# The small per-expert tensors of a mixture-of-experts stage are laid behind its large buffers

## The chip, the cores and the metric

The kernel runs on one core of one Trainium2 chip. The metric is the device time of one execution in microseconds, as the median of three runs. The core's engines are TensorE (PE, with its weight load as PEld), VectorE (DVE), ScalarE (ACT), GpSimd (POOL) and SyncE (SP), which issues transfers.

## The reference, cut to what matters

One block over eight images of 512 channels and 32 x 32 pixels: layer norm over channels, attention with eight heads, residual; then layer norm over tokens, an expert layer in which each of 16 experts picks 128 tokens of each image, and a residual.

```python
x = x + attention(_ln_c(x), Wq, bq, Wk, bk, Wv, bv, Wo, bo)
t = _to_tokens(x)                                   # 8 images, 1024 tokens, 512 channels
t = t + _L0_ffn_ref(_ln_t(t), gate_weight, w1, b1, w2, b2)

def _L0_ffn_ref(x, gate_weight, w1, b1, w2, b2):    # E = 16 experts, k = 1024 // 16 * 2 = 128
    logits = jnp.einsum('bsd,de->bse', x, gate_weight)
    affinity = jax.nn.softmax(logits, axis=-1).transpose(0, 2, 1)
    gating, index = jax.lax.top_k(affinity, k)
    x_in = jnp.take_along_axis(x[:, None, :, :], index[..., None], axis=2)
    h = jax.nn.gelu(jnp.einsum('bekd,edh->bekh', x_in, w1) + b1[None, :, None, :])
    x_e = jnp.einsum('bekh,ehd->bekd', h, w2) + b2[None, :, None, :]
    out = out.at[...].add(gating[..., None] * x_e)  # scattered to the picked tokens
```

## The kernel before

`program` first runs `attention` over the eight images and then `experts`. Each function opens its own SBUF tensors and gives them back at its end; they are laid one behind the other in the order of the `sb(...)` calls. All values are float32; matmuls multiply in fp32r, where each operand is kept as a high and a low part and three products (high x high, high x low, low x high) are added in PSUM.

The expert stage starts with the top-k search on DVE (L1293 to L1296: 16 rounds of MAX8, FIND_INDEX8 and MATCH_REPLACE8 over `work`, 128 rows of 1024 affinities). PE turns the result, and DVE writes the row numbers `idx` and the gates.

Then `every_expert` runs 16 experts, all engines through the same loop, in step by semaphores alone. An expert has two groups (g = 0, 1) of four images, 512 tokens. For a group:

- PE, first product (L1320, helper `products` at its own line): four blocks (m) of 12 matmuls, 48 in a row, into `p1`. Stationary is a 128x128 piece of the weights `ws`, moving are 512 columns of `xT`.
- ACT adds `b1s` and takes the gelu into `hf` (L1213); DVE splits that into `hT` high (L1261) and low (L1263).
- PE, second product (L1357): four blocks (j) of 12 matmuls into `p2`. Stationary is a 128x128 piece of `hT`, moving are 512 columns of `ws`. Between them PE turns the gathered tokens `xg` of the next group into `xr` (L1330): eight transposes ahead of the first block, four ahead of the second and four ahead of the third; the last two blocks follow each other. ACT copies `xr` into `xT` high (L1200), DVE makes `xT` low (L1248).
- DVE adds `b2s` into `y0` (L1280), ACT multiplies by the gate column `gatec` into `y` (L1225), and POOL adds the rows of `y` to the output in DRAM by an indirect transfer over `idxc` (L1157). POOL gathers the next expert's tokens into `xg` the same way (L1146).

Weights: `load` on SP (L1121 to L1124) brings an expert's w1 and w2 (1 MB each) into the single buffer `wraw`, and b1 and b2. It is issued when DVE has split all of the expert before and made the last `y0` of the expert before that. DVE splits `wraw` into `ws` in eight chunks (L1241 high, L1243 low), the first of them in group 0 between m = 2 and m = 3.

In the attention stage the helper `products` at L790 runs the projections in the same form (12 matmuls, 128x128 stationary, 512 columns moving, fp32r) from `nT`, `wqk` and `PT`, which lie as the build lays them at the same place before and after the change. L846 turns `prob` there, and L728 is DVE's subtraction that makes the low part of `PT`, of the form of L1248.

Of the kernel before, what the change touches and what calls it, by code (L numbers as in the profile page):

```python
# [18 lines left out]
U32 = mybir.dt.uint32  # L19
# [4 lines left out]
P = 128  # L24
B, C, N = 8, 512, 1024
NT = N // P
KC = C // P
# [988 lines left out]
def program(nc, out, x, wT, b_row, b_col, gate, w1, w2, b1, b2):  # L1016
    n2 = nc.dram_tensor("n2_rows", [B, N, C], F32).ap()
    aff = nc.dram_tensor("affinities", [B, E, N], F32).ap()
    with ExitStack() as ctx:
        ident = ctx.enter_context(nc.sbuf_tensor("ident", [P, P], F32))  # L1020
        idx = ctx.enter_context(nc.sbuf_tensor("idx", [P, E * B], U32))
        gates = ctx.enter_context(nc.sbuf_tensor("gates", [P, E * B], F32))
        ident_made = ctx.enter_context(nc.semaphore("ident_made"))
        with nc.Block() as block:
            @block.gpsimd
            def _(pool):
                nc.gpsimd.memset(ident[:, :], 0.0).then_inc(ident_made, 1)
                pool.wait_ge(ident_made, 1)
                nc.gpsimd.affine_select(out=ident[:, :], in_=ident[:, :], compare_op=ALU.not_equal, fill=1.0,
                                        base=0, pattern=[[-1, P]], channel_multiplier=1).then_inc(ident_made, 1)  # L1030
                pool.wait_ge(ident_made, 2)
        attention(nc, x, wT, b_row, b_col, gate, out, n2, aff, ident[:, :])
        experts(nc, aff, w1, w2, b1, b2, out.rearrange("b n c -> (b n) c"), n2.rearrange("b n c -> (b n) c"),
                ident[:, :], idx[:, :], gates[:, :])


def experts(nc, aff_dram, w1, w2, b1, b2, out_rows, n2_rows, ident, idx, gates):
# [7 lines left out]
    with ExitStack() as ctx:  # L1045
        def sb(name, shape, dt=F32):
            return ctx.enter_context(nc.sbuf_tensor(name, shape, dt))
# [3 lines left out]

        wraw = sb("wraw", [P, 2 * KC, FF])
        ws = sb("ws", [P, 2, 2, 2 * KC, FF], F32R)
        b1s = sb("b1s", [P, 2, KC])
        b2s = sb("b2s", [P, 2, C])
        idxc = sb("idxc", [P, 2, B], U32)
        gatec = sb("gatec", [P, 2, B])
        xg = sb("xg", [P, 2, G, C])
        xT = sb("xT", [P, 2, 2, KC, COLS], F32R)
        hf = sb("hf", [P, 2, COLS])  # L1060
# [6 lines left out]
        posf = sb("posf", [P, CAP])  # L1067
        base_i = sb("base_i", [P, B, E], mybir.dt.int32)
        base_f = sb("base_f", [P, B, E])
        xr = ctx.enter_context(nc.psum_tensor("xr", [P, 2, 512], F32))  # L1070
        p1 = ctx.enter_context(nc.psum_tensor("p1", [P, 2, 512], F32))
        p2 = ctx.enter_context(nc.psum_tensor("p2", [P, 4, 512], F32))
# [330 lines left out]
```

## Time and profile before

| | us |
|---|---|
| median of three runs | 3368.14 |
| lowest and highest | 3366.99, 3368.26 |
| span of the profiled execution | 3365.4 |
| PE busy in it | 3156.5 (94%) |
| DVE, ACT, POOL busy | 2319.6, 1998.9, 1293.8 |

The profile gives for the profiled execution its span, from the first to the last instruction, and no other time; between it and the median lie 2.7 us. The span divides at about 2500 us: attention before, the expert stage behind it. The stage begins with some 60 us in which PE waits for the top-k search, and from about 2575 us to 3353 us PE runs the experts. A row of the timeline merges instructions of one kind that follow each other: start, time from the first start to the last end, and their count. Matmuls overlap, so the spacing of two groups is read from the starts of their rows.

### The profile page before, as it was taken

The page shows a single profiled execution, that of the slowest core. Times are in us where ns is not written, and L with a number is a line of the kernel's source. Part 1 is how long each engine was busy: PE and PEld are TensorE (multiplying, and loading weights), DVE is VectorE, ACT ScalarE, POOL GpSimd, SP SyncE. Part 2 cuts the span into 40 slices and gives each one's busy share as a digit, 9 for nine tenths or more (in the row PEclk, how much of TensorE's full clock was granted, in tenths as well). Part 3 has the DMA queues.
Part 4 walks back from the last instruction along what each step waited for, and adds up shares of the span by engine and source line. Part 5 has one row for each costly group of instructions (what it writes and reads, how often), then busy time and mean ns, then how long its engine had stood idle before and what let it go on. Part 6 is the DMA issues. An engine that isn't in the chain of part 4 may idle for free. (4 is left out here: it accounts for less than half of the span.)

```text
span 3365.4 us, 56592 instructions
## 1 busy us (share of the span) xinstructions
PE 3156.5 (94%) x18562; PEld 2702.6 (80%) x18562; DVE 2319.6 (69%) x3649; ACT 1998.9 (59%) x3833; POOL 1293.8 (38%) x1536
## 2 busy tenths in 40 slices
PE   6999999999999999999999999999954999999998
PEld 5988888788878887887888788888843888888886
DVE  5877587678768775875787687767756556555553
ACT  4876678478748856884787488568821333333332
POOL 1335234424523352344235233523432444444443
PEclk9999999999999999999999999999976999999999
DMA  6012111310220131113102201311132566655664
GB/s 219 26 51 104 49 51 39 113 53 26 81 97 26 51 109 45 51 40 112 53 26 95 84 26 51 113 28 37 39 114 52 139 125 139 139 135 122 150 135 59
DMA packets 108960, 269.39 MB, mean 80 GB/s; under 512 B 13456, under 2 KB 21648, under 8 KB 97936
## 3 DMA queue, kind: packets, MB, share of 16 engines
q1 hardware_dynamic: 80016, 198.80, 17.6%
q0 software_dynamic: 28672, 67.13, 11.3%
q8 instruction: 150, 2.46, 0.3%
q14 instruction: 122, 1.00, 0.1%
HBM read 158.40 MB, written 73.92 MB: 69 GB/s over the span
## 5 line engine op out<-in xcount | busy, mean ns | idle before, releaser
L728 DVE TENSOR_TENSOR PT<-ring,PT 128x512 fp32r<-128x512 f32 x1024 | 674.9, 686 | 226.5 <-ACT PT L476 220.1
L670 DVE TENSOR_REDUCE nmax<-S 128x1 f32<-128x1024 f32 x512 | 620.2, 1211 | 97.1 <-PE S L835 80.6
L878 PE MATMUL O<-PT,V 128*128 128x256 f32 x4096 | 677.1, 290 | 0.0
L396 POOL TENSOR_SCALAR rinv_bc<-ones,rinv 128x128 f32<-128x128 f32 x512 | 302.8, 603 | 950.3 <-DVE rinv L736 950.0
L846 PE MATMUL ring<-ident,prob 128*128 128x128 f32 x4096 | 623.3, 276 | 31.6 <-DVE qs L663 17.6
L476 ACT ACTIVATE PT<-ring 128x512 fp32r<-128x512 f32 x1024 | 581.6, 597 | 92.5 <-PE ring L846 79.8
L835 PE MATMUL S<-kd,qs 128*128 128x512 f32 x2048 | 600.2, 417 | 20.4 <-issue 17.9
L467 ACT ACTIVATE prob<-S,nmax 128x1024 f32<-128x1024 f32 x512 | 571.7, 1117 | 66.2 <-DVE nmax L670 66.2
L878 PEld LDWEIGHTS O<-PT,V 128*128 128x128 f32 x4096 | 577.4, 189 | 39.0
L846 PEld LDWEIGHTS ring<-ident,prob 128*128 128x128 f32 x4096 | 467.5, 141 | 72.0 <-DVE PT L728 31.6
L835 PEld LDWEIGHTS S<-kd,qs 128*128 128x128 f32 x2048 | 352.3, 191 | 72.6 <-issue 20.8
L1357 PE MATMUL p<-ws,hT 128*128 128x512 f32 x1536 | 381.6, 400 | 0.0
L1320 PE MATMUL p<-xT,ws 128*128 128x512 f32 x1536 | 366.0, 397 | 1.5 <-DVE xT L1248 1.5
L1320 PEld LDWEIGHTS p<-xT,ws 128*128 128x128 f32 x1536 | 290.1, 189 | 72.3 <-issue 1.9
L1357 PEld LDWEIGHTS p<-ws,hT 128*128 128x128 f32 x1536 | 281.4, 188 | 61.9 <-DVE hT L1263 0.3
L1157 POOL DMA_INDIRECT out_dram<-y,idxc x128 | 203.2, 1588 | 293.4 <-ACT y L1225 263.6
L411 POOL TENSOR_TENSOR tmp<-tmp 64x256 f32<-64x256 f32 x256 | 190.9, 746 | 307.2 <-ACT tmp L526 289.2
L790 PE MATMUL ring<-nT,wqk 128*128 128x512 f32 x1152 | 268.2, 392 | 3.0
L790 PEld LDWEIGHTS ring<-nT,wqk 128*128 128x128 f32 x1152 | 214.4, 188 | 51.5 <-DVE PT L728 6.9
L1213 ACT ACTIVATE hf<-p,b1s 128x512 f32<-128x512 f32 x128 | 88.1, 688 | 244.3 <-PE p L1320 229.4
L915 PE MATMUL S<-wo,nT 128*128 128x512 f32 x768 | 202.9, 416 | 0.0
L414 POOL TENSOR_TENSOR oT<-tmp 64x256 f32<-64x256 f32 x256 | 187.5, 733 | 20.1
(115 smaller groups left out, 3721.1 us busy)
## 6 DMA issues: line engine op xcount, KB each, us to landing
kd<-kd SPq DMA_DIRECT2D x128, 256.0 KB, 3.6
wraw<-w_dram SPq DMA_DIRECT2D x32, 1024.0 KB, 6.7
wqk<-wqk_split SPq DMA_DIRECT2D x24, 1024.0 KB, 4.8
xt<-x_dram SPq DMA_DIRECT2D x16, 1024.0 KB, 7.2
PT<-wv_split SPq DMA_DIRECT2D x7, 2048.0 KB, 8.5
oT<-x_dram SPq DMA_DIRECT2D x24, 512.0 KB, 3.6
out_dram<-oT SPq DMA_DIRECT2D x48, 256.0 KB, 8.0
n_rows<-oT SPq DMA_DIRECT2D x48, 256.0 KB, 2.4
```

Source lines behind the costliest of these rows:

```text
L396: last_bc = nc.gpsimd.tensor_scalar(rinv_bc[:, k % 2, j, :], ones[:, :], rinv[:, 2 * k + j:2 * k + j + 1], None, ALU.mult)
L467: nc.scalar.activation(prob[:, s % 2, :], S[:, s % 2, :], ACT.Exp, bias=nmax[:, s:s + 1], accum_out=rsum[:, s:s + 1]).then_inc(exp_done, 1)
L476: nc.scalar.activation(PT[:, 0, u // 2 % 2, 4 * c:4 * c + 4, u % 2 * P:u % 2 * P + P], ring[:, k % 2, :].rearrange("p (m q) -> p m q", m=4 ...
L670: nc.vector.tensor_reduce(nmax[:, s:s + 1], S[:, s % 2, :], AX.X, ALU.max, negate=True).then_inc(max_done, 1)
L728: nc.vector.tensor_tensor(PT[:, 1, here[0], here[1], here[2]], ring[:, k % 2, :].rearrange("p (m q) -> p m q", m=4), PT[:, 0, here[0], her ...
L790: last_mm = nc.tensor.matmul(dst, l, r, start=(n == 0), stop=(n == len(pairs) - 1))
L835: last_mm = nc.tensor.matmul(S[:, s % 2, 512 * m:512 * m + 512], qs[:, odd, i * P:(i + 1) * P], kd[:, odd, l, 512 * m:512 * m + 512], star ...
L846: last_t = nc.tensor.transpose(ring[:, k % 2, m * P:(m + 1) * P], prob[:, u % 2, (4 * c + m) * P:(4 * c + m + 1) * P], ident)
L878: last_mm = nc.tensor.matmul(O[:, m % 2, 0:QC], V[:, t, head // 2, 2 * (head % 2):2 * (head % 2) + 2, :].rearrange("p h d -> p (h d)"), PT ...
L1157: pool.indirect_dma_start(out=out_rows, out_offset=bass.IndirectOffsetOnAxis(ap=idxc[:, k, G * g + j:G * g + j + 1], axis=0), in_=y[:, g, ...
L1320: last = nc.tensor.matmul(dst, l, r, start=(n == 0), stop=(n == len(pairs) - 1))
L1357: prod = nc.tensor.matmul(p2[:, j, :], hT[:, l, c, j * P:(j + 1) * P], ws[:, k, w, KC + c, :], start=(c + n == 0), stop=(c == KC - 1 and n ...
```

## The change

Four tensors of `experts` are opened behind all others instead of between `ws` and `xg`. They hold 32 bytes (`b1s`), 4096 (`b2s`), 64 (`idxc`) and 64 (`gatec`) on each partition, 4256 in all, or 8 x 512 + 160.

```diff
         wraw = sb("wraw", [P, 2 * KC, FF])
         ws = sb("ws", [P, 2, 2, 2 * KC, FF], F32R)
-        b1s = sb("b1s", [P, 2, KC])
-        b2s = sb("b2s", [P, 2, C])
-        idxc = sb("idxc", [P, 2, B], U32)
-        gatec = sb("gatec", [P, 2, B])
         xg = sb("xg", [P, 2, G, C])
         xT = sb("xT", [P, 2, 2, KC, COLS], F32R)
...
         base_i = sb("base_i", [P, B, E], mybir.dt.int32)
         base_f = sb("base_f", [P, B, E])
+        b2s = sb("b2s", [P, 2, C])
+        b1s = sb("b1s", [P, 2, KC])
+        idxc = sb("idxc", [P, 2, B], U32)
+        gatec = sb("gatec", [P, 2, B])
```

The instructions of every engine stand in the same order before and after, with the same shapes. The addresses, in bytes on a partition, as the build gives them:

| tensor | before | mod 512, mod 64 | after | mod 512, mod 64 |
|---|---|---|---|---|
| wraw | 18048 | 128, 0 | 18048 | 128, 0 |
| ws | 34432 | 128, 0 | 34432 | 128, 0 |
| xg | 104224 | 288, 32 | 99968 | 128, 0 |
| xT | 120608 | 288, 32 | 116352 | 128, 0 |
| hf | 153376 | 288, 32 | 149120 | 128, 0 |
| hT | 157472 | 288, 32 | 153216 | 128, 0 |
| y0, y | 173856, 177952 | 288, 32 | 169600, 173696 | 128, 0 |
| work | 194336 | 288, 32 | 190080 | 128, 0 |
| b2s | 100000 | 160, 32 | 200832 | 128, 0 |
| b1s | 99968 | 128, 0 | 204928 | 128, 0 |
| idxc | 104096 | 160, 32 | 204960 | 160, 32 |
| gatec | 104160 | 224, 32 | 205024 | 224, 32 |

All lie 128 bytes past a multiple of 512 because four constants of 32 bytes each come ahead of everything. The attention stage's wqk (18048), nT (59008), kd (99968), prob (149120) and PT (157312) lie at 128 mod 512 and 0 mod 64 too, as does ident (16512), and don't move.

## Rows read from the trace of the kernel before

**Rows 1.** Table by stretch: length, then busy time of each engine, clock, DMA.
```profile
2700.00:2800.00 100.00, 99.99 (x462) 80.78 (x461) 57.48 (x99) 31.14 (x49) 45.91 (x38) 1.00 0.62 134
```

**Rows 2.** Lines L790, L1320, L1357: duration of one matmul, minimum, median and maximum.
```profile
L790 PE MATMUL O<-PT,nT x768: 387/389/776, 25.9 to 2192.4; 128*128 128x512 f32 x192
...
L1320 PE MATMUL p<-xT,ws x1536: 388/397/763, 2575.2 to 3341.1; 128*128 128x512 f32 x192
...
L1357 PE MATMUL p<-ws,hT x1536: 388/394/503, 2588.5 to 3352.4; 128*128 128x512 f32 x192
```

**Rows 3.** Timeline of PE in the attention stage: start, length, line, count.
```profile
36.59 3.02 PE L790 MATMUL O<-PT,nT 128*128 128x512 f32 x12
39.44 0.60 PE L802 MATMUL ring<-ident,xt 128*128 128x128 f32 x4
39.80 11.16 PE L790 MATMUL O<-PT,nT 128*128 128x512 f32 x48
50.79 0.39 PE L790 MATMUL ring<-nT,PT 128*128 128x512 f32 x1
...
112.53 11.18 PE L790 MATMUL ring<-nT,wqk 128*128 128x512 f32 x48
...
123.55 0.60 PE L846 MATMUL ring<-ident,prob 128*128 128x128 f32 x4
```

**Rows 4.** Timeline of PE in the middle of the expert stage.
```profile
2819.57 11.40 PE L1320 MATMUL p<-xT,ws 128*128 128x512 f32 x48
2830.81 1.04 PE L1330 MATMUL xr<-ident,xg 128*128 128x128 f32 x8
...
2835.01 3.04 PE L1357 MATMUL p<-ws,hT 128*128 128x512 f32 x12
2837.89 0.60 PE L1330 MATMUL xr<-ident,xg 128*128 128x128 f32 x4
2838.24 5.84 PE L1357 MATMUL p<-ws,hT 128*128 128x512 f32 x24
2843.92 11.39 PE L1320 MATMUL p<-xT,ws 128*128 128x512 f32 x48
```

**Rows 5.** Table by stretch of blocks of 48: PE, PEld, DVE, ACT, POOL, clock, DMA.
```profile
39.80:51.00 11.20, 11.20 (x52) 9.28 (x51) 3.45 (x7) 3.13 (x5) 6.18 (x5) 1.00 1.05 347
112.60:123.40 10.80, 10.80 (x48) 8.94 (x49) 7.14 (x12) 4.70 (x8) 1.18 (x2) 1.00 0.34 81
...
3330.20:3341.30 11.10, 11.10 (x49) 8.93 (x48) 4.15 (x7) 2.79 (x4) 2.68 (x2) 1.00 0.45 59
```

**Rows 6.** Timeline of all engines, same expert, from the weight load on.
```profile
2820.65 0.33 SPq L1121 DMA_DIRECT2D wraw<-w_dram  x1
...
2830.47 0.43 DVE L1241 CAST ws<-wraw 128x512 fp32r<-128x512 f32 x1 [0.40 <-DMA wraw<-w_dram]
...
2830.94 0.69 DVE L1243 TENSOR_TENSOR ws<-wraw,ws 128x512 fp32r<-128x512 f32 x1
2831.01 0.69 ACT L1213 ACTIVATE hf<-p,b1s 128x512 f32<-128x512 f32 x1 [2.12 <-PE p L1320]
...
2834.60 0.42 PEld L1330 LDWEIGHTS xr<-ident,xg 128*128 128x128 f32 x4 [0.39 <-DVE xT L1248]
```

**Rows 7.** Waits in the expert stage: total us, times, longest.
```profile
DVE ws L1241 <- DMA wraw<-w_dram: 7.2, 13, 0.8
```

**Rows 8.** Chain that ended last: a piece of it.
```profile
2675.12 9.74 DMA wraw<-w_dram
```

**Rows 9.** Groups by line, shapes apart: busy us, mean ns.
```profile
L728 DVE TENSOR_TENSOR PT<-ring,PT 128x512 fp32r<-128x512 f32 x1024 | 674.9, 686 | 226.5 <-ACT PT L476 220.1
...
L1248 DVE TENSOR_TENSOR xT<-xr,xT 128x512 fp32r<-128x512 f32 x128 | 85.4, 687 | 30.8 <-ACT xT L1200 25.1 <-issue 5.7
```

**Rows 10.** The same view, top-k search.
```profile
L1293 DVE MAX8 top<-work 128x8 f32<-128x1024 f32 x16 | 19.7, 1228 | 8.0 <-DMA work<-affinities 7.5
```

**Rows 11.** The tile wraw: transfers, issue to landing.
```profile
DMA to landing us min/median/max: 4.7/6.7/9.7
```

## The prediction

> **What bounds the kernel now.** I read the page's header first, then the table by stretch. The last quarter of the span is the expert stage, and that is the only stage whose buffers move. A stretch of 100 us out of its middle reads: PE busy 99.99 us, granted clock 1.00, DVE 57%, ACT 31%, POOL 46%, DMA engines 62% [rows 1]. PE is the bound, and it is so in every such stretch from the stage's first matmul on. So a change that only moves addresses can show in three places: the rate of matmuls, the one other chain that PE sometimes waits on, and the short ends of the stage (the top-k search ahead of it, the first gather, the last scatter). No instruction is added, removed or moved; the order on all engines is the same row for row.
>
> **What the change does to addresses.** The small tensors sum to 4,256 bytes, 8 x 512 + 160. Before, xg and all behind it lie 288 bytes past a multiple of 512, so 32 past a multiple of 64; after, 128 past a multiple of 512, so 0 past a multiple of 64. This is not "at multiples of 512", but it is where wraw, ws and every large buffer of the attention stage already lie. The trace of before therefore holds both kinds of operand. I use it as the experiment.
>
> **Matmuls, the term that decides.** All three lines do the same thing: groups of 12 products in fp32r, 128x128 stationary, 512 columns moving. In L790 (attention) both operands lie at 0 of 64. In L1320 the moving one, xT, lies at 32; in L1357 the stationary one, hT, does. The medians of one are 389 ns (L790, all three forms), 397 ns (L1320) and 394 ns (L1357) [rows 2]. Ends are modelled, so I go by starts. A block of 12 in L790 behind four transposes runs from 36.59 to 39.44, 2.85 us; the next, of 48, from 39.80 to 50.79, 10.99; a third, also of 48, from 112.53 to 123.55, 11.02 [rows 3]. Both blocks of 48 have the same slow entry as the 12, so 36 matmuls take 8.14 to 8.17 us: **0.2265 us each**. L1320's 48 run from 2819.57 to 2830.81: 11.24 us, **0.2342 each** with no slow entry. L1357: 12 in 2.88 us (2835.01 to 2837.89), 24 in 5.68 (2838.24 to 2843.92), so 12 more cost 2.80, **0.2333 each** [rows 4].
>
> Why I put this down to the address: the other candidates can be read off one table. The DMA share was 1.05 in the fast block at 39.8 and 0.34 in the fast one at 112.6; it was 0.45 in the last, slow, L1320 block at 3330.2. The granted clock is 1.00 in all three. DVE and ACT are busier beside the fast block at 112.6 (7.14 and 4.70 us of 10.8) and POOL beside the fast one at 39.8 (6.18 of 11.2) than any of them beside the slow one (4.15, 2.79, 2.68 of 11.1) [rows 5]. Nor does the change bring two operands into a relation that the trace has not: afterwards the large buffers of the stage are equal modulo 2048, as those of attention are. What is left is the 32 bytes. One pair of rows speaks against it: the transposes L1330 read xg at 32 of 64 and four of them take 0.60 us [rows 4], as four of L846 do, whose prob lies at 0 [rows 3]. They move 128 columns of plain f32 and take longer for each column, so they need not show it; I take no gain from them.
>
> The sum, if the expert matmuls go at the attention rate:
> - L1320, 1536 matmuls = 32 blocks: 11.24 - 48 x 0.2265 (10.87) = 0.37 each, 11.8 us.
> - L1357, blocks of 12 behind transposes: 2.88 to 2.85, 0.03 each. There are 62, but the first of each expert's group 0 waits for DVE anyway (below), which leaves 46: 1.4 us.
> - L1357, 31 blocks of 24: 5.68 - (2.85 + 12 x 0.2265 = 5.57) = 0.11, 3.4 us. The last 48: 0.3 us.
> - Together 16.9 us. Lower bound: L1320's blocks only reach 11.02 as measured with a slow entry, 32 x 0.22 = 7.0, and L1357 gives nothing.
>
> **What comes late next.** Part of this is taken back. SP issues the weight load of the expert after next when DVE has made the last y0 (2820.65), and it lands ten microseconds later: DVE starts the first split, L1241, at 2830.47 after a wait of 0.40 for it. On DVE there follow in a row L1243 (to 2831.63), the pair of hT for m=3, a second split pair and L1248 for xT; PE's third turn, at 2834.60, waits for that xT [rows 6]. So the block of 12 ahead of it took 3.00 instead of 2.88. DVE waited for the load 13 times, 7.2 us in all, at most 0.8 [rows 7], and in six experts the chain that ended last runs through that transfer (9.74 us, and five like it) [rows 8]. The start of this chain is tied to PE's end of the previous group, and its length is set by DMA and DVE. If L1320's block shrinks by 0.37 inside it, PE arrives earlier and waits. At 2830.47 the slack is 0.07 us (hf is ready at 2831.70, DVE free at 2831.63), so 0.30 of 0.37 is lost; where the chain runs through the load, all of it. I take 0.33 x 13 = **4.3 us lost**. Bounds: 0, if the load lands 0.4 us earlier; 13 x 0.37 = 4.8.
>
> **DVE, ACT and POOL.** The same subtraction out of PSUM takes 686 ns where its SBUF operands lie at 0 of 64 (L728) and 687 where they lie at 32 (L1248) [rows 9]; the pairs that stay in SBUF and those of ACT are close together too. On engines with 40% slack and more that is nothing. Only the top-k search has DVE alone on the path: 48 passes over work, like L1293's 16 of 1228 ns [rows 10], 59 us. I take 0 for them too; if they felt the 32 bytes as PE does (3%) they would give 1.8 us, and I allow that either way.
>
> **DMA.** xg's rows are written, and y's read, in 2 KB pieces at the new offset. Exposed are only the first gather, the last scatter, and the load's landing in the chain above. No row holds a gather at another offset; the bounds come from the spread of the weight load, whose own addresses don't move: 4.7 to 9.7 us by what runs beside it [rows 11]. I take 0 and allow 0.2 us per expert, 2.6 us, either way.
>
> The Trainium skill, "DMA: Bandwidth & Descriptors", section "How a descriptor splits into AXI transactions", says that a descriptor which starts off a 256-byte boundary still pays for the bytes below its start. By that rule, an estimate, y's 2048 bytes go from 65 beats (32 past) to 68 (128 past), 5% more, and the sum would lose some 3 us. No row of this case shows it.
>
> **Rivals.**
> 1. Both operands cost, as summed: 16.9 - 4.3 = 12.6. Against the median, which is 2.7 us over the span (I leave that as it is): 3368.1 - 12.6 = **3355.5**. With no loss in the chain 3351.2, and 3349 if the top-k search gains its 1.8 as well. Chance 0.72.
> 2. Only one operand's address matters, the other line's rate having another cause (the order of its weights, say). Moving alone: 11.8 - 4.3 = 7.5, 3360.6. Stationary alone (the block inside the chain keeps its length): 1.4 + 3.4 + 0.3 = 5.1, 3363.0. For it: no row holds a line at one offset and then at the other, and L1320 and L1357 differ in more than that. Against: both lines miss the same rate by nearly the same amount. Chance 0.08.
> 3. No change, 3368, within 3366 to 3369. The rate would be one of the expert stage itself. For it: L1330's transposes, and DVE and ACT, which don't feel the 32 bytes. Against: the last L1320 block, with little beside it, is as slow as those under full load. Chance 0.14.
> 4. Slower. Place: the weight load beside the last scatters and gathers. Mechanism: transfers from y and into xg take longer at 128 past 512, and the load lands D later in the 13 experts in which DVE already waits. Without the matmul gain, D = 0.52 us decides (13 x 0.52 = 6.7, 0.2%), 3375; with it, D would have to pass 1.8 us. Chance 0.06.
>
> The Trainium skill, "SBUF — State Buffer", section "Door 1: The DMA port swizzle", gives SBUF lines of 16 bytes, with full speed for consecutive accesses. By that rule 32 and 0 of 64 are alike and rival 3 is right, 3368. The starts of L790 and L1320 speak against it.
>
> **How the numbers follow.** A measurement of this kernel tells 0.2% (6.7 us) from no change: its three runs spread over 1.3 us. The range goes from 3349 (rival 1 with its upper bounds) to 3365.5 (rival 1 with the lower bound of the matmul gain, 7.0 - 4.3 = 2.7, hence 3365.4; rival 2's far end, 3363.0, lies inside); outside lie rivals 3 and 4, 0.2. Faster by over 0.2%, below 3361.4: rival 1 and half of rival 2, 0.76. Within 0.2%: 0.18. Slower: 0.06.
>
> **What the profile after would show.** Medians of L1320 and L1357 at 389; L1320's blocks of 48 start to start 10.87 to 10.90; the period of two groups 48.5 us before, 47.8 after in experts with the wait; PE idle before L1330 in group 0 grown by about 0.3 us each, ended by DVE xT; the wait of L1241 for the load grown from 7.2 to some 11 us. L1330's four at 0.60 still. If L1320 keeps 397 the argument on addresses is wrong; if matmuls fall to 389 and the total falls by 17, the loss in the chain is.

## The result, and the profile after

The changed kernel takes **3358.65 us** (median of ten runs) beside 3368.2 for the one before (also of ten): a ratio of 0.9973, with an interval of 0.9965 to 0.9982. That is 9.6 us less, inside the range of 3349 to 3365.5 and 3.2 us above the forecast of 3355.5. The profiled execution has a span of 3356.4 us.

The matmuls do what the sum said. Medians of one and the timeline of PE in the middle of the expert stage, after:

```profile
L1320 PE MATMUL p<-xT,ws x1536: 389/389/764, 2573.8 to 3332.3; 128*128 128x512 f32 x192
L1357 PE MATMUL p<-ws,hT x1536: 387/389/499, 2588.4 to 3343.4; 128*128 128x512 f32 x192
```

```profile
2808.34 3.02 PE L1357 MATMUL p<-ws,hT 128*128 128x512 f32 x12
2811.20 0.60 PE L1330 MATMUL xr<-ident,xg 128*128 128x128 f32 x4
2811.55 5.72 PE L1357 MATMUL p<-ws,hT 128*128 128x512 f32 x24
2817.11 11.05 PE L1320 MATMUL p<-xT,ws 128*128 128x512 f32 x48
2827.99 1.03 PE L1330 MATMUL xr<-ident,xg 128*128 128x128 f32 x8
2828.78 2.99 PE L1357 MATMUL p<-ws,hT 128*128 128x512 f32 x12
2832.45 0.66 PE L1330 MATMUL xr<-ident,xg 128*128 128x128 f32 x4 [0.67 <-DVE xT L1248]
```

Beside [rows 2, 4]: 397 and 394 ns have both become 389. A block of 48 in L1320 runs from 2817.11 to 2827.99, 10.88 us instead of 11.24; 24 of L1357 take 5.56 instead of 5.68, and 12 of them 2.86 instead of 2.88. The four transposes keep their 0.60.

The last two rows show what took part of it back. This block of 12 lasts 3.67 us, from 2828.78 to 2832.45, because PE then waits 0.67 us for DVE. The timeline of the same expert on SP and DVE, and the waits of the stage (total us, times, longest):

```profile
2818.19 0.33 SPq L1121 DMA_DIRECT2D wraw<-w_dram  x1
...
2828.46 0.43 DVE L1241 CAST ws<-wraw 128x512 fp32r<-128x512 f32 x1 [1.12 <-DMA wraw<-w_dram]
```

```profile
DVE ws L1241 <- DMA wraw<-w_dram: 14.4, 13, 1.6
PE xr L1330 <- DVE xT L1248: 8.8, 14, 0.9
```

Before, DVE waited 7.2 us for the load [rows 7]; now 14.4, again 13 times. PE now loses 8.8 us to xT in 14 places. Before it was 0.6 us in three:

```profile
PE xr L1330 <- DVE xT L1248: 0.6, 3, 0.2
```

The stretch of [rows 1] reads, after:

```profile
2700.00:2800.00 100.00, 98.57 (x465) 81.29 (x464) 59.24 (x101) 31.89 (x50) 46.24 (x39) 1.00 0.62 136
```

PE is busy for 98.57 us instead of 99.99: it now stands idle for over 1% of the stretch.

### The profile page after: what moved, and what is told of

Its sections match the earlier page's. It is cut to its first block and busy times, and to the rows that moved or that the text cites. A ratio compares the mean times of both kernels' runs of the same rounds, so it can differ in the third digit from the quotient of the medians.

```text
span 3356.4 us, 56592 instructions
## 1 busy us (share of the span) xinstructions
PE 3139.9 (94%) x18562; PEld 2700.8 (80%) x18562; DVE 2316.6 (69%) x3649; ACT 2000.3 (60%) x3833; POOL 1294.9 (39%) x1536
## 3 DMA queue, kind: packets, MB, share of 16 engines
q0 software_dynamic: 28672, 67.13, 11.2%
## 5 line engine op out<-in xcount | busy, mean ns | idle before, releaser
L1357 PE MATMUL p<-ws,hT 128*128 128x512 f32 x1536 | 375.6, 397 | 0.2 <-DVE hT L1263 0.2
L1320 PE MATMUL p<-xT,ws 128*128 128x512 f32 x1536 | 356.4, 391 | 1.5 <-DVE xT L1248 1.5
L1320 PEld LDWEIGHTS p<-xT,ws 128*128 128x128 f32 x1536 | 290.3, 189 | 62.5 <-issue 1.9
L1357 PEld LDWEIGHTS p<-ws,hT 128*128 128x128 f32 x1536 | 281.1, 188 | 57.3 <-DVE hT L1263 1.4
L790 PE MATMUL ring<-nT,wqk 128*128 128x512 f32 x1152 | 268.8, 392 | 3.0 <-DVE PT L728 0.3
L790 PEld LDWEIGHTS ring<-nT,wqk 128*128 128x128 f32 x1152 | 214.4, 188 | 52.0 <-DVE PT L728 6.8
L1200 ACT ACTIVATE xT<-xr 128x512 fp32r<-128x512 f32 x128 | 73.0, 598 | 211.7 <-PE xr L1330 211.7
```

Source lines behind the costliest of these rows:

```text
L790: last_mm = nc.tensor.matmul(dst, l, r, start=(n == 0), stop=(n == len(pairs) - 1))
L1320: last = nc.tensor.matmul(dst, l, r, start=(n == 0), stop=(n == len(pairs) - 1))
L1357: prod = nc.tensor.matmul(p2[:, j, :], hT[:, l, c, j * P:(j + 1) * P], ws[:, k, w, KC + c, :], start=(c + n == 0), stop=(c == KC - 1 and n ...
```

## The experiments

Two questions: is it really the 32 bytes of an operand that cost, and is the load's landing what kept the gain from being whole? Each kernel is edited from the one after the change unless it says otherwise. A block's length is always read from its start to the start of the next row. The added lines move the numbers: L1320 is L1321 to L1326 in them, L1357 is L1358 to L1363, L1330 L1331 to L1336.

**The load's landing taken away, in both layouts.** `wraw` is doubled and each weight load goes out one expert earlier. The edit, once on the kernel before and once on the one after:

```diff
-        wraw = sb("wraw", [P, 2 * KC, FF])
+        wraw = sb("wraw", [P, 2, 2 * KC, FF])
...
-        w_in = sem("w_in")
+        w_in = [sem(f"w_in{i}") for i in range(2)]
...
-                    sp.wait_ge(ws_lo, (e + k) * WCH + 2 * WCH)
+                    sp.wait_ge(ws_lo, (e + k) * WCH + WCH)
                     sp.sem_inc(sp_passed2, 1)
+                    load_w(e + k + 2, k)
                     sp.wait_ge(y0_done, (e + k) * (2 * G) + 2 * G)
-                    load(e + k + 2, k)
+                    load_b(e + k + 2, k)
...
-                    dve.wait_ge(w_in, e * 32 + 32)
+                    dve.wait_ge(w_in[k], (e - k) * 16 + 32)
```

> The layout of before (xT, hT at 32 of 64), with wraw doubled, so that an expert's weight load is issued one expert earlier and can't be late. My theory (the load's landing takes back part of the gain of the change): here matmuls keep 11.23 us per block of 48 of L1320, and only the excess of the blocks of 12 in group 0 goes, of which 13 lie between 3.00 and 3.25 us: from 3.5 us over 2.85 each to some 2.4, so about 1 to 2 us faster than before, 3366 to 3367. DVE's wait in L1241 for wraw falls from 7.2 to 0. Rival (the load only shows where the clock or the attention stage shifts, and PE never waits for it): exactly the time of before, and in the twin with the layout of after nothing either.

> The layout of after with wraw doubled. My theory: the change saves 16.9 us of matmul time and the load's landing takes back 7 to 8, so without that chain this is 7 to 9 us faster than after: 3350 to 3352, and 15 to 17 us faster than its twin with the layout of before. PE's idle time before L1330 ended by DVE xT falls from 8.8 us to under 2. Rival (part of the matmul gain is lost elsewhere, in transfers or in the clock): the time stays near 3358.

With the layout of before: 3368.37 us, ratio to before 0.9999 (0.9990 to 1.0008). With the layout of after: 3353.39 us, 0.9955 (0.9942 to 0.9969). Neither trace has a wait of L1241 for `wraw` any more. PE, layout of before, then layout of after:

```profile
2884.14 5.84 PE L1361 MATMUL p<-ws,hT 128*128 128x512 f32 x24
2889.82 11.39 PE L1324 MATMUL p<-xT,ws 128*128 128x512 f32 x48
2901.05 1.03 PE L1334 MATMUL xr<-ident,xg 128*128 128x128 f32 x8
```

```profile
2876.10 2.98 PE L1361 MATMUL p<-ws,hT 128*128 128x512 f32 x12
2879.09 0.66 PE L1334 MATMUL xr<-ident,xg 128*128 128x128 f32 x4
...
2882.71 5.74 PE L1361 MATMUL p<-ws,hT 128*128 128x512 f32 x24
2888.29 11.04 PE L1324 MATMUL p<-xT,ws 128*128 128x512 f32 x48
2899.17 1.03 PE L1334 MATMUL xr<-ident,xg 128*128 128x128 f32 x8
```

```profile
PE xr L1334 <- DVE xT L1252: 0.6, 1, 0.6
```

Between the twins lie 15.0 us, where the sum of matmuls had said 16.9 and the change alone gave 9.6. So the early load is worth 5.3 us after the change and nothing clear before it, and the doubled buffer restores most of the 7.3 us that were missing. That I expected 1 to 2 us for the layout of before and found 0.2 is within the interval. After the change I had expected 7 to 9 us and 3350 to 3352; by medians it is less. The two profiled executions agree better with the sum: from the first matmul of L1320 to the end of the last matmul PE takes 777.7 us in one and 761.2 in the other, 16.5 apart.

**One operand moved, with all behind it.** Gaps of 32 bytes on both sides of `xT`, then of `hT`:

```diff
+        gap_a = sb("gap_a", [P, 8])
         xT = sb("xT", [P, 2, 2, KC, COLS], F32R)
+        gap_b = sb("gap_b", [P, 8])
```

> The layout of after with a gap of 32 bytes ahead of and behind xT: only xT, the moving operand of L1320, lies at 32 of 64. If each operand counts by itself: L1320 back at a median of 397 ns and 11.24 us for 48, L1357 stays at 389 and 5.57 for 24; the time goes up by about 11 us less what the load's landing took (4 to 7): 3363 to 3366. If only hT matters, or the whole stage's placing: no change of L1320 from 389.

> The layout of after with a gap of 32 bytes ahead of and behind hT: only hT, the stationary operand of L1357, lies at 32 of 64. If each operand counts by itself: L1357 back at a median of 394 ns, 5.68 us for 24 and 2.88 for 12, L1320 stays at 389 and 10.88 for 48; the time goes up by about 5 us to 3363 or 3364. If only the moving operand matters: L1357 stays at 389, 5.57, and the time at 3358.

3367.56 us, 0.9995 (0.9986 to 1.0005), and 3362.75 us, 0.9981 (0.9972 to 0.9990). Moving `xT` cost more than expected (3363 to 3366), and the rows say why. In the order of the two edits:

```profile
2886.59 5.84 PE L1359 MATMUL p<-ws,hT 128*128 128x512 f32 x24
2892.27 11.34 PE L1322 MATMUL p<-xT,ws 128*128 128x512 f32 x48
2903.45 1.04 PE L1332 MATMUL xr<-ident,xg 128*128 128x128 f32 x8
```

```profile
2887.72 5.86 PE L1359 MATMUL p<-ws,hT 128*128 128x512 f32 x24
2893.42 11.06 PE L1322 MATMUL p<-xT,ws 128*128 128x512 f32 x48
2904.32 1.04 PE L1332 MATMUL xr<-ident,xg 128*128 128x128 f32 x8
```

In the second kernel L1357 alone is slow (5.70 and 10.90), as expected. In the first, L1320 is slow (11.18), as it should be, but so is L1357 (5.68), although its `hT` lay at 0 of 64. The two gaps together had moved it by 64 bytes, to 192 past a multiple of 512. Being at a multiple of 64 was not enough, and my explanation was in doubt.

**Place or difference.** Two kernels that tell an operand's own place from its distance to the other operand. In the first, 32 bytes stand ahead of `wraw`, so that everything, `ws` too, lies at 160 of 512, off 64 together. In the second, `ws` alone is moved, by 32, with 480 bytes behind it, so that nothing else changes modulo 512. Every 128x128 piece and every row of 512 columns starts a multiple of 512 bytes into its tensor, so the tensors' addresses give the difference of each pair of operands modulo 512.

```diff
+        gap_a = sb("gap_a", [P, 8])
         wraw = sb("wraw", [P, 2 * KC, FF])
```

```diff
+        gap_a = sb("gap_a", [P, 8])
         ws = sb("ws", [P, 2, 2, 2 * KC, FF], F32R)
+        gap_a_end = sb("gap_a_end", [P, 120])
```

> The layout of after with 32 bytes ahead of wraw: every buffer of the expert stage, ws too, lies 160 past a multiple of 512, at 32 of 64, so that stationary and moving operand are equal modulo 512 again but both off 64. If the place of an operand in itself counts: L1320 and L1357 slow, 394 to 397 ns in the median and at least 11.2 and 5.68 us for 48 and 24; time 3365 to 3370. If it is the difference between stationary and moving operand that counts (32 of 64 apart in before, 0 in after and in attention): both stay at 389, 10.88 and 5.57, and the time stays at 3358.

> The layout of after with ws alone moved by 32 bytes: now xT and hT lie at 0 of 64 and ws at 32, so L1320's stationary and L1357's moving operand is the one that is off, the other way round from before. My theory after the run with all buffers at 160: only the difference of the two operands counts, whichever moves. Then both lines are slow, L1320 at 11.0 to 11.25 for 48 and L1357 at 5.68 for 24, 3364 to 3369. If it were xT's and hT's place, or a penalty on one role only, one line or both would stay at 10.88 and 5.57.

All at 160: 3359.9 us, 0.9968 (0.9957 to 0.9980), as fast as the change. `ws` alone: 3367.51 us, 0.9996 (0.9987 to 1.0006), the time of before. In this order:

```profile
2885.20 5.74 PE L1358 MATMUL p<-ws,hT 128*128 128x512 f32 x24
2890.77 11.04 PE L1321 MATMUL p<-xT,ws 128*128 128x512 f32 x48
2901.65 1.04 PE L1331 MATMUL xr<-ident,xg 128*128 128x128 f32 x8
```

```profile
2890.24 5.83 PE L1359 MATMUL p<-ws,hT 128*128 128x512 f32 x24
2895.90 11.36 PE L1322 MATMUL p<-xT,ws 128*128 128x512 f32 x48
2907.10 1.03 PE L1332 MATMUL xr<-ident,xg 128*128 128x128 f32 x8
```

With every operand off 64, but all by the same 32 bytes, a block of 48 takes 10.88 us and 24 of L1357 take 5.57. With `xT` and `hT` in their good places and `ws` moved, both lines are slow, 11.20 and 5.66. So it is **not the place of an operand; it is the difference between the stationary and the moving one**. The cause that I had stated falls here.

**xT alone, xT and hT by 64.** Gaps of 32 (or 64) bytes ahead and 480 (or 448) behind:

> The layout of after with xT alone moved by 32 bytes, all others at 128 past a multiple of 512 (in the earlier run of this kind the buffers behind xT had moved by 64). If the moving operand's place counts in L1320 alone: L1320 slow, 394 to 397 ns, 11.2 for 48; L1357 stays at 389, 5.57 for 24; time 3363 to 3365. If L1357 is slow here too, it isn't an operand's place but something that the two lines share.

> The layout of after with xT and hT alone moved by 64 bytes: they lie 192 past a multiple of 512, at 0 of 64 but 64 of 128; ws and all others stay. In the run that moved xT by 32 the L1357 blocks were slow too (5.68 for 24), although hT there was at 0 of 64: it lay at 192. If a multiple of 64 is enough, as I wrote: both lines at 389 ns, 3358. If a multiple of 128 is wanted, or equality modulo 128 with ws: both slow, L1320 near 11.2 for 48 and L1357 at 5.68 for 24, 3364 to 3369.

3366.3 us, 0.9989 (0.9980 to 0.9999), and 3366.55 us, 0.9987 (0.9977 to 0.9996). The first is above the 3363 to 3365 that I expected; its blocks are as expected.

```profile
2890.87 5.74 PE L1359 MATMUL p<-ws,hT 128*128 128x512 f32 x24
2896.45 11.36 PE L1322 MATMUL p<-xT,ws 128*128 128x512 f32 x48
2907.65 1.03 PE L1332 MATMUL xr<-ident,xg 128*128 128x128 f32 x8
```

```profile
2887.55 5.85 PE L1361 MATMUL p<-ws,hT 128*128 128x512 f32 x24
2893.24 11.16 PE L1324 MATMUL p<-xT,ws 128*128 128x512 f32 x48
2904.24 1.03 PE L1334 MATMUL xr<-ident,xg 128*128 128x128 f32 x8
```

With `xT` alone moved L1357 is fast (5.58) and L1320 slow (11.20): each line goes by its own pair. At a difference of 64 both are slow, L1320 less so (11.00).

**Equal modulo what.** `xT` by 128 and `hT` by 256, then the two swapped:

> The layout of after with xT moved by 128 and hT by 256 bytes, so that L1320's operands differ by 128 and L1357's by 256 modulo 512. It asks modulo what the two must be equal. 48 of L1320 took 11.23 at a difference of 160 (before), 11.20 at 32 and 11.00 at 64. If the modulus is 128: both lines fast, 10.88 and 5.57, 3358. If it is 256: L1357 fast, L1320 slow or in between, 10.9 to 11.0. If it is 512: both off. If the cost falls as the difference rises, L1320 near 10.9 and the rule is one of distance.

> The twin of the run with xT at 128 and hT at 256: now xT is moved by 256 and hT by 128 bytes. There L1320 (difference 128) was slow, 11.20 us for 48, and L1357 (difference 256) fast, 5.57 for 24. If the rule is that the two operands' addresses must be equal modulo 256, for both lines: L1320 fast, 10.88, and L1357 slow, 5.68 for 24; time 3362 to 3365. If the two lines have rules of their own (L1320 wanting equality modulo 512, L1357 only modulo 128): L1320 stays near 11.2 and L1357 at 5.57, 3364 again.

3364.75 us, 0.9988 (0.9978 to 0.9997), and 3361.58 us, 0.9974 (0.9964 to 0.9985).

```profile
2884.65 5.71 PE L1361 MATMUL p<-ws,hT 128*128 128x512 f32 x24
2890.20 11.36 PE L1324 MATMUL p<-xT,ws 128*128 128x512 f32 x48
2901.40 1.04 PE L1334 MATMUL xr<-ident,xg 128*128 128x128 f32 x8
```

```profile
2886.73 5.82 PE L1361 MATMUL p<-ws,hT 128*128 128x512 f32 x24
2892.39 11.08 PE L1324 MATMUL p<-xT,ws 128*128 128x512 f32 x48
2903.31 1.03 PE L1334 MATMUL xr<-ident,xg 128*128 128x128 f32 x8
```

The line with 256 between its operands is fast in both kernels (5.55 for 24, then 10.92 for 48), the one with 128 slow (11.20, then 5.66). Of the differences tried, those that are 0 modulo 256 are fast and the others slow, in both lines: the operands should be **equal modulo 256**. Differences below 32, and 96 and 192, were not tried. The rows of all kernels together, by the difference of the two operands (the run with `ws` moved has its 32 the other way round):

| difference, bytes | 48 of L1320, us | 24 of L1357, us |
|---|---|---|
| 0 (after; all at 160; one line each with `hT` or `xT` alone at 32) | 10.88 to 10.90 | 5.56 to 5.58 |
| 32 | 11.18 to 11.20 | 5.66 to 5.70 |
| 64 | 11.00 | 5.68, 5.69 |
| 128 | 11.20 | 5.66 |
| 160 (before) | 11.24 | 5.68 |
| 256 | 10.92 | 5.55 |

The rows are of one expert. Taken over the 31 such blocks of each line in each trace, the medians lie within 0.03 us of these.

**What the change says of itself.** 384 bytes ahead of `wraw` put all buffers at real multiples of 512:

> The layout of after with 384 bytes ahead of wraw: every buffer of the expert stage at a real multiple of 512, which is what the change says of itself. If 0 of 128 is all that a matmul wants: L1320 and L1357 as in after, 389 ns, 10.88 and 5.57; time 3358 within 2 us. If 256 or 512 matters to matmuls, they get faster still, below 0.2265 each. If it matters to transfers, the weight load's landing or the gathers' get shorter by 0.1 us or more and the time falls below 3357.

3359.05 us, 0.9966 (0.9955 to 0.9978). Nothing more is gained in time, nor by the matmuls (medians of 10.88 and 5.58): a multiple of 512 is worth no more to them than 128 or 160 past one. Of the transfers that can't be said so firmly. DVE's wait for the load is shorter here, 12.9 us beside 14.4 after the change and 15.3 with all at 160, one trace of each:

```profile
DVE ws L1242 <- DMA wraw<-w_dram: 12.9, 13, 1.4
```

The loads themselves are shorter by 0.1 us each than after the change. I had named 0.1 us as a sign that the place matters to transfers, together with a time below 3357, and the time did not fall. It stays open.

**A better version.** With `wraw` doubled, the first block of 12 in group 0 still took 2.99 us (2876.10 to 2879.09, above). On DVE a split pair of 1.1 us stands ahead of the turns; here it goes behind the first two:

```diff
-                        if not last and g == 0 and m >= 2:
+                        if not last and g == 0 and m == 2:
                             split_chunk(e + 1, 1 - k, m - 2)
...
                     for j in range(2):
                         if more:
                             turn(v + 1, 1 - g, j)
+                    if not last and g == 0:
+                        split_chunk(e + 1, 1 - k, 1)
```

> The layout of after with wraw doubled, and in group 0 the second of the split pairs on DVE stands behind the first two turns instead of ahead of them. With wraw doubled alone the first block of 12 in group 0 still took 3.00 us instead of 2.85, because xT came late from DVE; if the split pair (1.1 us) is what it queued behind, these 16 fall to 2.85, 2.2 us less: 3351 against 3353.4. If the lateness has another cause: 3353 again, and the blocks stay at 3.00.

**3349.04 us**, ratio to before 0.9940 (0.9926 to 0.9954), the fastest kernel of the study and 9.6 us under the change. The block of 12 now takes 2.83:

```profile
2870.78 2.99 PE L1363 MATMUL p<-ws,hT 128*128 128x512 f32 x12
2873.61 0.60 PE L1336 MATMUL xr<-ident,xg 128*128 128x128 f32 x4
```

I had expected 2.2 us from this and 3351; the medians are 4.35 apart. In the two traces the period of an expert, from one first block of L1320 to the next, falls from 47.51 to 47.27 us. That is 3.6 us over 15 experts, 2.7 of them in this block. The rest of the gap between the medians is not accounted for.

## Why the prediction was right, and where it was not

*The rate of matmuls.* Right, and close in size. Forecast were 0.2265 us each, 10.87 for 48 and 5.57 for 24; measured 10.88 and 5.56. The gain summed to 16.9 us; over the whole traces it comes to 16.2, since a block of L1320 gains 0.35 and not 0.37, and the first one gains nothing. The part on the transposes (no gain) held too: 0.60.

*The cause.* Wrong. The prediction said "What is left is the 32 bytes", the place of one operand off a multiple of 64. The rows of before could not tell this from a difference between two operands, since in them every fast line has difference 0 and every slow one 160. I looked at relations between operands only for a new one that the change might bring, and not for one that it takes away. For a layout with every operand at 32 of 64 my cause would have forecast slow matmuls, and the run with all at 160 is fast. The forecast came out because both readings agree for this edit; as to the cause, that was luck. Why the difference counts is not shown.

*What comes late next.* The mechanism was right, the term too small: 4.3 us against 7.5. I sum the first block of 12 of the 16 groups 0 over 2.85 us each: 3.5 us before, 11.0 after. I had let the load's own length stand. It grew. In the expert shown, from its issue to L1241, it went from 9.82 us (2820.65 to 2830.47) to 10.27 (2818.19 to 2828.46). Over the 14 loads of the loop, from the issue of the first transfer to the landing of the second, the mean went from 9.90 to 10.15 us. In the 13 experts in which DVE waits that is some 3.3 us, and my term lacked 3.2. The view of the tile `wraw` has it for the single transfers (beside [rows 11]):

```profile
DMA to landing us min/median/max: 4.7/7.0/10.0
```

DVE's wait for the load in the experiments tells the two parts apart:

| fast lines | DVE's wait for the load, us | mean load, us |
|---|---|---|
| neither (before, `xT` at 32 with all behind it, `ws` at 32, difference 64) | 7.2, 8.3, 7.9, 7.6 | 9.87 to 9.96 |
| L1320 alone (`hT` at 32; 256 and 128) | 10.0, 11.4 | 9.84, 9.94 |
| L1357 alone (`xT` alone at 32; 128 and 256) | 11.2, 10.8 | 10.14, 10.12 |
| both (after, all at 160, all at 512) | 14.4, 15.3, 12.9 | 10.15, 10.22, 10.04 |

Of these, with `hT` at 32, then `xT` alone at 32:

```profile
DVE ws L1243 <- DMA wraw<-w_dram: 10.0, 13, 1.0
```

```profile
DVE ws L1243 <- DMA wraw<-w_dram: 11.2, 13, 1.2
```

When L1320 alone is faster, the load keeps its length and DVE comes earlier to it: that part I had. When L1357 is faster, the load takes longer, in each of the five kernels: that part I had not. Why it takes longer is not shown. That it then runs beside more of the scatters, which follow L1357, was not tested.

Rival 4 put a later load down to the new offsets of `xg` and `y`. That is not it. With `ws` alone moved, `xg` and `y` lie at the offsets of after (modulo 512), both lines are slow, and the wait and the load are those of before (9.90 us in the mean):

```profile
DVE ws L1243 <- DMA wraw<-w_dram: 7.9, 12, 1.0
```

The forecast for the sign missed with the term: the wait of L1241 was to grow to some 11 us and grew to 14.4, and the period of two groups was to fall to 47.8 us where DVE waits and fell to 48.2 (median).

*The entry of the stage.* The first block of L1320 took 1.3 us more in the profiled execution after. PE runs it while the clock comes up after the top-k search. Before, then after:

```profile
2575.17 12.74 PE L1320 MATMUL p<-xT,ws 128*128 128x512 f32 x48 [1.50 <-DVE xT L1248]
```

```profile
2573.76 14.03 PE L1320 MATMUL p<-xT,ws 128*128 128x512 f32 x48 [1.50 <-DVE xT L1248]
```

The tables by stretch (columns as in [rows 5]) show the start of this block, before and after:

```profile
2575.20:2581.00 5.80, 5.80 (x20) 4.62 (x21) 0.00 (x0) 1.40 (x2) 3.40 (x4) 0.76 0.62 159
```

```profile
2573.80:2580.00 6.20, 6.20 (x15) 4.85 (x16) 0.00 (x0) 0.68 (x1) 3.40 (x4) 0.51 0.58 167
```

The granted clock went from 0.50 to 1.00 at 2578.0 us before and at 2579.9 after, 2.8 and 6.1 us into the block. It is no effect of the layout: the two kernels with doubled `wraw`, one in each layout, both have 13.8 from start to start, and over all 14 traces the block takes either 12.3 to 12.7 or 13.8 to 14.1, with fast and slow lines in both groups. Nor does it explain the miss in the medians, since a single execution shows it. I took no term for it, and none was to be had.

*The account of the spans.* 31 blocks of L1320 by 0.35, 10.8; L1357 5.4; against them 7.5 for the chain and 1.3 for the first block. That leaves 7.4, and the first block began 1.4 us earlier, together 8.8 of the 9.0 us between the spans. That it began earlier is not the change's doing as far as the traces tell: over the 14 of them it begins between 2571.6 and 2578.8 us.

*The rivals.* Rival 3 (no change, 3368) is out. So is rival 2: both lines went to 389 ns, and each goes slow by itself when its own pair is put apart. The Trainium skill's lines of 16 bytes ("SBUF — State Buffer", section "Door 1: The DMA port swizzle") don't tell 32 from 0 of 64. For the place itself the runs agree (3359.9 us with all at 32 of 64), but that rule says nothing of two operands that are read at once. By the rule on descriptors off a 256-byte boundary (the Trainium skill, "DMA: Bandwidth & Descriptors", section "How a descriptor splits into AXI transactions") the transfers would gain from all at 512 and lose a little with all at 160. The kernel's time shows nothing of it (3359.05 and 3359.9 us against 3358.65). DVE's waits (12.9 and 15.3 against 14.4) go the way of the rule, with one trace of each. The step from before to after doesn't: with `ws` alone moved, `y` starts 128 past a 256-byte boundary instead of 32, and the load takes no longer.

## What to carry to other kernels

Where PE is the bound, compare the time of one matmul with that of the same shape elsewhere in the same trace; 3% between two lines of one form is worth a question. Lay the tensors that meet as stationary and moving operand at addresses equal modulo 256, and keep small tensors of 32 or 64 bytes behind them; padding to a round address by itself gained nothing here. That is shown for one form of matmul, so measure it for yours. And when the bound gets faster, add up again every chain that starts and ends on it, its transfers too: here a load for which PE had lost almost nothing before took back 7.5 of 16.2 us.

## What the runs showed of the hardware

An fp32r matmul of 128x128 by 512 columns in a long row took 0.2267 us (10.88 by 48) where the addresses of its operands were equal modulo 256, and 0.229 to 0.234 where they differed by 32, 64, 128 or 160, whichever of the two was moved. In the kernel before, the matmuls of a slow row start 228 to 238 ns apart all through it, those of a fast row after the change 226 or 227, so every matmul pays and not a few. The cost doesn't rise with the difference: L1320 has 11.20 at 32, 11.00 at 64 and 11.20 at 128. Transposes of 128 columns in f32 showed none of it. I had not expected this dependence on a pair of addresses.

At a granted clock of 0.50 the slow layout cost nothing that shows: in the first block matmuls started 426 or 427 ns apart before and after the change alike.
